# Attention output gathered by DMA and divided with channels on partitions, part of the work on GpSimd

## What was changed

The copied `pv` is no longer turned. V now lies in the even rows of each head's 32 and ones in the odd rows, so that every channel has its sum of probabilities in the row beside it. Two DMAs a step gather even rows (numerators) and odd rows (denominators) of `pv_sb` into `gathered`, channels on partitions. Once two steps have arrived, VectorE takes the reciprocal of 128 x 512 denominators, GpSimd multiplies, ScalarE rounds to the high part, and GpSimd subtracts for the low part. GpSimd also splits the row maxima, and the projection runs one step later. The last three `pv` copies go to VectorE, and the last half of the channels is divided and split by VectorE in two halves of the tokens. All places "turn" leave `pair_order`.

```diff
+DVE_COPIES = STEPS - 3
@@ order of the pairs
-                if u == 0 and n > 0 and n % G == 0:
-                    pair_order.append(("turn", n // G - 1, 1))
-                if u in (2, 3) and n > 0 and n % G == 0:
+                if u in (2, 3) and n > G and n % G == 1:
                     pair_order.append(("y", n // G - 1, u - 2))
-                if u == 3 and n >= 0 and n % G == G - 1:
-                    pair_order.append(("turn", n // G, 0))
@@ sync
+            def gather_pv(n):
+                i, g = n // G, n % G
+                c, first = g // 2, HALF * (g % 2)
+                sp.wait_ge(s_pve, n + 1)
+                if i:
+                    sp.wait_ge(s_atl, C * (i - 1) + c + 1)
+                for odd in range(2):
+                    sp.dma_start(gathered[first:first + HALF, odd, c, :],
+                                 pv_sb[n % 2][odd:P:2]).then_inc(s_mv[n % 2], 16)
@@ gpsimd
+            def normalise(i, c):
+                pool.wait_ge(s_den, C * i + c + 1)
+                pool.tensor_tensor(gathered[:, 0, c], gathered[:, 0, c], gathered[:, 1, c],
+                                   ALU.mult).then_inc(s_norm, 1)
+            def attn_lo(i, c):
+                pool.wait_ge(s_ate, C * i + c + 1)
...
+                pool.tensor_tensor(attn_t[1][:, c], gathered[:, 0, c], attn_t[0][:, c].bitcast(F32),
+                                   ALU.subtract).then_inc(s_atl, 1)
+            for n in range(-1, STEPS):
...
+                if n > 0 and n % 2 == 0:
+                    normalise((n - 2) // G, (n - 2) % G // 2)
+                if n + 3 < STEPS:
+                    split_max(n + 3)
+                if n + 1 < STEPS:
+                    select(n + 1, *TILE_EXPS[3])
@@ scalar
-            def turned_attn(i, c):
+            def attn_hi(i, c, tokens=slice(0, T)):
...
+                act.copy(attn_t[0][:, c, tokens], gathered[:, 0, c, tokens]).then_inc(s_ate, 1)
...
+                if n > 0 and n % 2 == 0:
+                    attn_hi((n - 2) // G, (n - 2) % G // 2)
@@ vector
+            def reciprocal(i, c, tokens=slice(0, T)):
+                for n in range(2):
+                    dve.wait_ge(s_mv[n], 32 * (C * i + c + 1))
+                dve.reciprocal(gathered[:, 1, c, tokens], gathered[:, 1, c, tokens]).then_inc(s_den, 1)
...
                     if n + 3 < STEPS:
                         reduce_max(n + 3, u)
-                    if u == 4 and n >= 0 and n % G == G - 1:
-                        turned_attn(n // G, 0)
-                    if u == 4 and n >= 0:
-                        normalise(n)
-                if n + 3 < STEPS:
-                    split_max(n + 3)
-            turned_attn(B - 1, 1)
+                    if u == 3 and n >= DVE_COPIES:
+                        copy_pv(n)
+                    if u == 3 and n > 0 and n % 2 == 0:
+                        reciprocal((n - 2) // G, (n - 2) % G // 2)
+            halves = [slice(o * D, o * D + D) for o in range(2)]
+            for tokens in halves:
+                reciprocal(B - 1, C - 1, tokens)
+                normalise(B - 1, C - 1, tokens)
+            for tokens in halves:
+                attn_lo(B - 1, C - 1, tokens)
@@ tensor
-            def turn_pv(n):
-                pe.wait_ge(s_pve, n + 1)
-                for t in range(TT):
-                    last = pe.transpose(bank[PV_BANK][:, t * P:(t + 1) * P], pv_sb[:, t * P:(t + 1) * P], ident[:])
-                last.then_inc(s_ot, 1)
-            def turn_attn(i, c):
...
-                for t in range(TT):
-                    last = pe.transpose(pair[b][:, 0, t * P:(t + 1) * P], attn[:, c, t, :], ident[:])
-                last.then_inc(s_pair, 1)
...
-                    if u == 4 and n >= 0:
-                        turn_pv(n)
```

More of the change, by code:

```diff
@@ L106, in build @@
         hl1 = sb("hl1", [P, 2, 4, T], F32R)
-        sb("spare", [P, 2 * 1024])
+        gathered = sb("gathered", [P, 2, C, T])
         stats = sb("stats", [P, TT, 6])
@@ L118, in build @@
         m_parts = [sb(f"m_parts{n}", [P, 2, HG, TT], F32R) for n in range(2)]
-        denom = [sb(f"denom{n}", [P, TT, HG]) for n in range(2)]
         with ExitStack() as pa:
@@ L137, in build @@
         with ExitStack() as pb:
-            attn = sb("attn", [P, C, TT, P], at=pb)
-            attn_t = [sb(f"attn_t_{part}", [P, C, TT, P], F32R, at=pb) for part in "hl"]
-            pv_sb = sb("pv_sb", [P, T], at=pb)
+            attn_t = [sb(f"attn_t_{part}", [P, C, T], F32R, at=pb) for part in "hl"]
+            pv_sb = [sb(f"pv_sb{n}", [P, T], at=pb) for n in range(2)]
             probs = [{t: sb(f"probs{n}_{t}", [P, HG, width(t)], at=pb) for t in range(TT)}
@@ L187, in build @@
         s_pv, s_pve = sem("pv_done"), sem("pv_copied")
-        s_ot, s_den, s_norm = sem("pv_turned"), sem("denominator_ready"), sem("attn_ready")
+        s_mv = [sem(f"pv_gathered{n}") for n in range(2)]
+        s_den, s_norm = sem("denominator_ready"), sem("attn_ready")
         s_atl = sem("attn_t_lo_ready")
-        s_at, s_ate, s_y, s_ye, s_out = (sem("attn_turned"), sem("attn_t_hi_ready"), sem("wo_done"),
-                                         sem("y_ready"), sem("out_stored"))
+        s_norm_end, s_atl_end = sem("last_attn_ready"), sem("last_attn_t_lo_ready")
+        s_ate, s_y, s_ye, s_out = sem("attn_t_hi_ready"), sem("wo_done"), sem("y_ready"), sem("out_stored")
         def w_chunk(n):
@@ L219, in build @@
                     pair_order.append(("max", n + 2, 0))
-                if u == 3 and n >= 0 and n % G == G - 1:
-                    pair_order.append(("turn", n // G, 0))
-        pair_order += [("y", B - 1, 0), ("turn", B - 1, 1)]
+        pair_order.append(("y", B - 1, 0))
         place = {key: at for at, key in enumerate(pair_order)}
@@ L313, in store_y @@
             def store_y(i):
[L314 to L320, removed]
+                for k in range(2):
+                    sp.wait_ge(s_free[buffer("y", i, k)], earlier("y", i, k) + 1)
+                sp.dma_start(out_t[i], res[:, TT * i:TT * i + TT, :]).then_inc(s_out, 16)
+            def gather_pv(n):
[7 more added lines that the diff above has]
+                                 pv_sb[n % 2][odd:P:2]).then_inc(s_mv[n % 2], 16)
             store_parts(0)
@@ L339, in _ @@
                     (store_q, store_k)[n % 2](B - 1, n // 2)
-                if i > 0 and g == 0:
+                gather_pv(n)
+                if i > 0 and g == 1:
                     store_y(i - 1)
-            store_y(B - 1)
-            sp.wait_ge(s_out, 16 * B)
+            for o in range(2):
+                t = slice(2 * o, 2 * o + 2)
+                sp.wait_ge(s_ye, o + 1)
+                sp.dma_start(out_t[B - 1, :, t], res[:, TT * (B - 1) + 2 * o:TT * (B - 1) + 2 * o + 2, :]).then_inc(s_out, 16)
+            sp.wait_ge(s_out, 16 * (B + 1))
         @block.gpsimd
@@ L420, in load_v @@
                 src = v_all[:, bass.ds(C * i + g // 2, 1), :, 64 * (g % 2):64 * (g % 2) + 64]
-                pool.tensor_copy(v_st[g % 2][:, :, :, 0:HD],
+                pool.tensor_copy(v_st[g % 2][:, :, :, 0:32:2],
                                  src.rearrange("p o t (h d) -> p (o t) h d", h=HG)).then_inc(s_vs, 1)
[L424 to L430, removed]
@@ L432, in _, with select @@
-            pool.wait_ge(s_ve, TT * B)
[L433 to L439, removed]
+            def select(n, tile, exps):
+                pool.wait_ge(s_exp, NX * n + exps)
+                diag = probs[n % 2][tile][:, :, 0:P]
+                pool.affine_select(diag, diag, [[0, HG], [1, P]], ALU.is_ge, 0.0,
+                                   base=0, channel_multiplier=-1).then_inc(s_sel, 1)
@@ new lines, in split_max @@
+            def split_max(n):
+                for u in (NP - 2, NP - 1):
+                    pool.wait_ge(s_free[buffer("s1", n, u)], earlier("s1", n, u) + 1)
+                pool.wait_ge(s_pair, filled("max", n - 2, 0))
+                parts = m_parts[n % 2]
+                pool.tensor_copy(parts[:, 0], m_neg[n % 2][:]).then_inc(s_mh, 1)
+                pool.wait_ge(s_mh, n + 1)
+                pool.tensor_tensor(parts[:, 1], m_neg[n % 2][:], parts[:, 0].bitcast(F32),
+                                   ALU.subtract).then_inc(s_m, 1)
@@ new lines, in normalise @@
+            def normalise(i, c):
[4 more added lines that the diff above has]
+                pool.wait_ge(s_ate, C * i + c + 1)
+                if c == 0 and i:
+                    pool.wait_ge(s_pair, filled("y", i - 1, 1))
+                pool.tensor_tensor(attn_t[1][:, c], gathered[:, 0, c], attn_t[0][:, c].bitcast(F32),
+                                   ALU.subtract).then_inc(s_atl, 1)
@@ new lines, in _ @@
+            pool.wait_ge(s_ve, TT * B)
+            for n in range(-1, STEPS):
+                if n + 1 < STEPS:
+                    if n >= 1:
+                        pool.wait_ge(s_pv, n)
+                    load_v((n + 1) // G, (n + 1) % G)
+                    select(n + 1, *TILE_EXPS[0])
```

(85 more changed lines are left out.)

4 lines of the change are left out of this document (1 added, 3 removed).

## What the kernel has to compute

```python
xn = _layernorm(x)
q, k, v = proj(Wq), proj(Wk), proj(Wv)          # (B, 16, T, 16), q and k with rotary
att = einsum('bhqd,bhkd->bhqk', q, k) / sqrt(16)
att = softmax(att + causal_mask)
out = einsum('bhqk,bhkd->bhqd', att, v).transpose(0, 2, 1, 3).reshape(B, T, D) @ Wo.T
return x + out + ffn(xn)      # gelu(xn @ Wg0) * (xn @ Wg1) @ W_linear, fp8 inputs
```

## Baseline

| what | value |
|---|---|
| median of three runs | 341.02 us (339.8 to 346.74) |
| the profiled execution's own time, and its span | 339.88 us, 338.0 us |
| busy over the span | PE 270.1, DVE 250.6, ACT 188.9, POOL 96.3 us |
| busy from 195 to 275 us, of 80 us | PE 72.2, DVE 58.5, ACT 49.3, POOL 20.8 us |
| reductions of `s1`, 128 x 1024, 128 x 768, 128 x 512 | 1220, 960, 686 ns each |
| POOL addition, 128 x 512 f32 in SBUF | 1472 ns |
| POOL select, 128 x 512 | 635 ns |
| last unit's copy of `pv` starts | 326.76 us |

### Its profile

One profiled execution on the slowest core, in us unless ns is written; L12 is line 12 of the kernel. 1 busy time (PEld: TensorE's weight loads), 2 busy tenths in 40 slices (PEclk: granted clock), 3 DMA queues, 4 the chain that ended last, 5 costly groups with the idle time before them and its releaser, 6 DMA issues. The chain is left out here.

```text
span 338.0 us, 5807 instructions
## 1 busy us (share of the span) xinstructions
PE 270.1 (80%) x2176; PEld 166.9 (49%) x2176; DVE 250.6 (74%) x400; ACT 188.9 (56%) x348; POOL 96.3 (28%) x135
## 2 busy tenths in 40 slices
PE   1456394997799599839699998899988999789973
PEld 1243272775586476425354554475544655455442
DVE  2999979799889957997767887668876688776022
ACT  3678347448448524510457776457765577656840
POOL 4654551133024111300023332123321233212420
PEclk9995879799699789975858999799997999999999
DMA  7930000255995335100033666525444244401001
GB/s 241 386 126 0 4 5 0 68 195 166 178 174 200 143 124 198 53 0 4 1 85 78 187 186 185 135 68 99 95 93 93 87 92 88 90 4 62 4 0 64
DMA packets 21379, 34.31 MB, mean 101 GB/s; under 512 B 1756, under 2 KB 8540, under 8 KB 21352
## 3 DMA queue, kind: packets, MB, share of 16 engines
q1 hardware_dynamic: 21352, 33.94, 36.7%
HBM read 18.94 MB, written 14.68 MB: 99 GB/s over the span
## 5 line engine op out<-in xcount | busy, mean ns | idle before, releaser
L558 ACT ACTIVATE probs<-pair_g 128x512 f32<-128x512 f32 (+2 forms) x128 | 64.6, 531 | 31.8 <-PE pair_g L1030 29.6
L429 POOL TENSOR_SCALAR_AFFINE_SELECT probs<-probs 128x512 f32<-128x512 f32 x64 | 40.6, 635 | 135.7 <-ACT probs L558 134.4
L675 DVE TENSOR_REDUCE m_neg<-pair_x 128x2 f32<-128x768 f32 (+3 forms) x53 | 57.1, 1078 | 18.4 <-PE pair_x L880 18.3
L1030 PE MATMUL pair_g<-q_st,k_st 50*128 50x512 f32 (+3 forms) x160 | 52.0, 390 | 12.9 <-DVE m_neg L675 6.6
L675 DVE TENSOR_REDUCE m_neg<-pair_y 128x2 f32<-128x1024 f32 (+3 forms) x40 | 39.8, 995 | 12.1 <-PE pair_y L880 11.8
L1061 PE MATMUL pair_u<-probs,v_st 128*32 128x128 f32 (+3 forms) x512 | 46.5, 462 | 0.6 <-DVE attn L786 0.5
L399 POOL TENSOR_TENSOR qk<-rot 128x512 f32<-128x512 f32 x16 | 23.6, 1472 | 80.2 <-DVE rot L651 80.2
L558 ACT ACTIVATE probs<-pair_u 128x512 f32<-128x512 f32 x64 | 33.2, 519 | 18.1 <-PE pair_u L1030 17.3
L893 PE MATMUL pair_x<-k_st,q_st 48*128 48x512 f32 (+3 forms) x138 | 38.6, 395 | 3.2 <-DVE m_neg L675 3.2
L1030 PEld LDWEIGHTS pair_g<-q_st,k_st 50*128 50x128 f32 x160 | 27.2, 196 | 26.6 <-DVE m_neg L675 7.8
L860 PE MATMUL pair_x<-w_qkv_h,xn_t_h 128*128 128x512 f32 x32 | 17.5, 547 | 17.0 <-DVE xn_t_l L597 11.8
(11 more groups left out here) (132 smaller groups left out, 610.6 us busy)
## 6 DMA issues: line engine op xcount, KB each, us to landing
q_scr<-hl SPq DMA_DIRECT2D x24, 256.0 KB
k_scr<-hl SPq DMA_DIRECT2D x24, 256.0 KB
q_st<-q_scr SPq DMA_DIRECT2D x32, 192.0 KB, 4.5
k_st<-k_scr SPq DMA_DIRECT2D x32, 192.0 KB, 5.0
res<-L_attn_x SPq DMA_DIRECT2D x4, 512.0 KB, 3.5
out<-res SPq DMA_DIRECT2D x4, 512.0 KB, 3.0
w_raw_gu<-L_ffn_w_gating SPq DMA_DIRECT2D x2, 512.0 KB, 5.3
w_raw_gu<-L_ffn_w_gating SPq DMA_DIRECT2D x1, 1024.0 KB, 8.2
```

The lines of the kernel that those rows point to most:

```text
L429: pool.affine_select(diag, diag, [[0, HG], [1, P]], ALU.is_ge, 0.0, base=0, channel_multiplier=-1).then_inc(s_sel, 1)
L558: act.activation(probs[(n + 1) % 2][tile][:, 2 * o + p:2 * o + p + nh, :], bank[S2_BANK[v % 3]][:, 0:nh * w].rearrange("p (h q) -> p h q", ...
L675: dve.tensor_reduce(heads, scores, AX.X, ALU.max, negate=True).then_inc(s_free[b], 1)
L1030: done = pe.matmul(bank[S2_BANK[v % 3]][:, hh * w:(hh + 1) * w], k_st[g][part, p + hh, j * P:(j + 1) * P], q_st[g][part, p + hh, j * P:T], ...
```

## Measured

Run time went up by 7.1%.

The changed kernel takes 365.56 us (median of five, 364.32 to 370.21) against 341.22 us before in the same comparison: 1.071 times the time, interval 1.067 to 1.075. Some executions of a kernel run a few per cent longer than its others at a lower clock: the medians in this document include them, the ratios leave them out, and the rows here are of an ordinary execution of the changed kernel, 366.21 us, span 364.5 us.

The account below looks back on a forecast made before the run. TensorE was taken to set the pace, tied to VectorE's reductions by two pairs of banks. About -0.2 us a step over 14 steps (-3 us), -2 us in the last three, +1 to +2 us tail: 338 us, range 326 to 349.

Parts of the forecast that it names:

- the price of the stand: TensorE waiting for the reciprocal and the reduction behind it: about 2.5 us every second step, 1.2 us a step.
- the gain: TensorE turns and low-part wait taken away in each step: about 1.4 us of a 10.1 us step.
- the turns of `pv`: Transposes of the copied `pv` on TensorE, taken away: about 0.65 us of TensorE a step saved.
- The other 3.0 us of the gain: Per step on TensorE: attention's turns, about 0.25 us, and the wait for the low part, about 0.5 us, both taken away.
- The price of a reciprocal: VectorE, 128 x 512 every second step: about 5.3 ns per element, about 2.9 us for 512.
- the 345 us stated: Alternative kernel time if the skill page's repeat count of 8 makes VectorE's 512-element reciprocal take 4.3 us.
- The rival that the reciprocal runs like a subtraction: VectorE's reciprocal takes 0.7 us, nearly all 1.4 us a step is kept, about 322 us; chance of over 2% faster 0.32.
- The last three steps: End of the step loop: loses a turn and ScalarE's copies, -2 us.
- The tail: After the last copy starts, 11.2 us: two turns traded for a 2 to 3 us gather and two 1.5 us half reciprocals, +1 to +2 us.

## Afterwards

### Why the prediction was wrong

The main cause: the reciprocal of 128 x 512 holds VectorE 3.34 us in one piece, TensorE runs out of score buffers and stands 3.3 us, and behind that its clock is 1.2 instead of 2.4 GHz for about 4.5 us. With matmuls put into that stand, and nothing else changed, the kernel took 356.5 instead of 365.6 us; with the reciprocal cut into four pieces placed after their data had come, 350.0 us; with copies in place of the reciprocals, the division left out, 340.7 us.

The forecast was 338 us in a range of 326 to 349, and 365.56 us was measured. Its sum was a gain of 1.4 us a step for work that TensorE no longer does, and a cost of 2.5 us of stand every second step: over four steps 5.6 us and 5.0 us. The measured account over four steps, by the starts of the copies of `pv`: before 42.30 us; with copies for reciprocals and the turn of `pv` put back unread 39.34 us, a gain of 2.96 us; with reciprocals and TensorE kept busy 44.04 us, so 4.70 us for two reciprocals at the full clock; the change as it is 48.32 us, so 4.28 us more for the clock. Both kernels in the middle of this account were granted a clock of 1.00 in these steps, and a plain step (one without a reciprocal, a projection or a turned attention) takes 8.62 and 8.63 us in them, so that clock and stand come apart.

Two steps of the forecast failed, the price of the stand and the gain. Over the whole kernel the gain is the larger miss: the sum had about 20 us of it (14 steps of 1.4 us), and the kernel with copies was 0.5 us faster than the kernel before by the medians, about 4 us by its ratio of 0.989. The reciprocals were to cost about 17 us (14 steps of 1.2 us) and cost 25 to 28 us, reckoned in the same two ways.

- The first step that failed: the stand behind the reciprocal was priced as time lost and no more. The forecast had 2.5 us every second step; TensorE stood 3.33 us, of which at the full clock 2.35 us lengthened the steps beyond what a copy did. What was missing is that TensorE came back from this stand at half the clock, 2.14 us more for each reciprocal. The kernel before showed it already: where TensorE stood 1.34 us for the low part of the turned attention, up to 211.8 us, the window from 214 to 216 us was granted 0.50.
- The second: the gain was too large by the turns of `pv`, its transposes on TensorE. They were counted as 0.65 us of TensorE a step, 2.6 us in four. A plain step took 8.64 us with them and 8.61 us without, and putting them back into the kernel with copies cost no time (0.990 of the kernel before with them, 0.989 without), while the clock from 190 to 300 us rose from 0.94 to 1.00. They lay where TensorE was not setting the pace. The other 3.0 us of the gain in four steps agree with the 2.96 us measured, but in part by luck: 1.40 us of that is clock, which the kernel before gains without the change when its own stand is filled with unread matmuls (40.90 us for four steps). The forecast put the rest down to the turn of attention, with its chain of high and low part; no run shows that by itself. Moving only the projection a step later in the kernel before gained nothing (340.9 us).
- The price of a reciprocal was a little low: 5.3 ns per element from 16 of them, 6.2 ns measured, 3.34 us where 2.9 was said. By the Trainium skill, page "VectorE: DVE Perf Modes", section "First, the fixed hardware budget", with its repeat count of 8, the estimate was 4.3 us; the trace lies between, and the measurement decides. Put into the sum, these 4.3 us give about 348 us (1.4 us more for each of seven reciprocals), not the 345 us stated. The rival that the reciprocal runs like a subtraction, in 0.7 us and with 322 us for the kernel, was wrong, and its sum too: a copy takes 0.69 us, and with copies the kernel took 340.7 us.
- The last three steps were to save 2 us and took 6.6 us more (27.4 against 20.8): the third projection has moved into them, and two whole reciprocals lie there. With copies they took 22.9 us, and with the reciprocals kept but ScalarE's rounding moved into the next step 24.8 us.
- The tail was to lose 1 to 2 us and lost 3.8. Gather and half reciprocals were sized about right (3.2 us and 1.75 us each); the twelve matmuls behind them, after a stand of 5.8 us and at a granted clock of 0.50 to 0.58, took 2.94 instead of 1.71 us.
- GpSimd's share, where the product, the low part and the split of maxima went, was harmless: the kernel with copies keeps all of it. ScalarE's waits for the product, up to 3.0 us, looked bad in the profile and cost little: with its part moved into the next step the kernel took 364.5 us, and what came back lay in the last three steps.

The Trainium skill, page "TensorE: Matmul & The Clock Gate", section "HAM oscillation — how this bites in real kernels", describes a matmul loop that waits for a DMA before each tile and starts every tile at the lower clock; the trace agrees, with 0.50 granted behind each of the six whole reciprocals between 200 and 330 us, and here the wait was for another engine instead of a DMA.

The cheap remedy lies elsewhere. Ten unread matmuls of 128 x 256 once a batch entry in the kernel before, where TensorE stands for the turned attention, gave 338.25 us, 0.988 of its time (0.978 to 0.998). The changed kernel with the reciprocals cut and the turn of `pv` put back unread only drew level, 342.3 us.

### What to carry to other kernels

Before a long instruction goes onto an engine that frees another's buffers, ask how long that other engine can run without it; if TensorE stands, add what the lower clock costs after the stand, read from a window behind a stand that the old trace already has. Cut the instruction, and put its first piece behind the moment when its data has landed: cut but too early it gained 5 us, cut and late 16 us. And TensorE work that fits into its waits is no gain when removed: here a plain step was as long without it (8.61 us) as with it (8.64 us). Before counting such a gain, look whether the removed work lies where TensorE sets the pace.

### What the runs showed of the hardware

- TensorE was granted 1.2 GHz for about 4.5 us after a stand of 3.3 us, and for about 3.4 us, from 213.5 to 216.9 us, in the step behind one of 1.3 us that had ended at 211.8 us. Unread bf16 matmuls in the stand held 2.4 GHz in both places.
- The clock also fell without such a stand: in the kernel with copies, a window shows 0.53 in a step where TensorE waited no more than 0.3 us at a time, and with four transposes a step put back (0.66 us) the clock was 1.00 from 190 to 300 us. What decides it stays open: in the last three steps of the kernel with the transposes put back, which have none of them, the clock fell to 0.55 and 0.52, where the kernel with copies alone kept 1.00.
- Each pass of the logarithm between exponentials brought two loads of 1.28 us on ScalarE.
- GpSimd raised four elements per partition to a power in 1.04 us in this kernel's layer norm (128 x 4, four times), where a multiplication of the same size took 0.20 us. An estimate from these two, about 0.2 us per element, puts a reciprocal of 512 elements made there as a power at about 100 us; it was not tried.
